# Dividing the attention context on three engines instead of one, with the q projection ahead of its transposes

**Profile.** One profiled execution on the slowest core, in us unless ns is written; L12 is line 12 of the kernel. 1 busy time (PEld: TensorE's weight loads), 2 busy tenths in 40 slices (PEclk: granted clock), 3 DMA queues, 4 the chain that ended last, 5 costly groups with the idle time before them and its releaser, 6 DMA issues.

```text
span 522.6 us, 12113 instructions
## 1 busy us (share of the span) xinstructions
PE 454.4 (87%) x3260; PEld 392.5 (75%) x3260; DVE 486.1 (93%) x3397; ACT 301.6 (58%) x607; POOL 335.7 (64%) x448
## 2 busy tenths in 40 slices
PE   5786689998989898989898999989898989699860
PEld 3545567887878797979787888878787979599860
DVE  2699999999999999999999999999999999984776
ACT  2534555665756656565667566656576565537452
POOL 4687554567676768585776767676767674726754
PEclk9966778999999999999999999999999999989995
DMA  7532100000000000000000000000000000000224
GB/s 238 168 95 81 41 1 1 2 2 2 3 0 3 2 1 1 2 2 1 3 1 2 1 2 3 1 2 1 2 3 1 1 2 2 3 0 1 82 81 161
DMA packets 12866, 13.05 MB, mean 25 GB/s; under 512 B 1152, under 2 KB 12672, under 8 KB 12800
## 3 DMA queue, kind: packets, MB, share of 16 engines
q1 hardware_dynamic: 12800, 12.29, 7.6%
HBM read 8.10 MB, written 4.19 MB: 24 GB/s over the span
## 4 chain that ended last, share of the span: by engine, by line
DVE 81%; PE 5%; issue 4%; DMA 3%; POOL 2%; ACT 2%; SPq 1%; DVEq 0%; POOLq 0%; ACTq 0%
DVE top L514 26%; DVE neg L520 20%; DVE kept L520 19%; DVE negmin L553 8%; DMA xres<-x_dram 3%; PE g_ps L924 2%; DVE st L540 2%; DVE xres L621 2%; DVE rden L569 1%; DVE mv L590 1%; SPq L275 1%; PE c_ps L1072 1%; PE s_ps L924 1%; DVE top L579 1%; DVE st L575 1%
## 5 line engine op out<-in xcount | busy, mean ns | idle before, releaser
L514 DVE MAX8 top<-neg 128x8 f32<-128x77 f32 x1024 | 149.2, 226 | 0.0
L520 DVE MATCH_REPLACE8 neg<-top,neg 128x77 f32<-128x77 f32 x512 | 107.8, 224 | 0.0
L520 DVE MATCH_REPLACE8 kept<-top,neg 128x77 f32<-128x77 f32 x512 | 107.0, 226 | 0.0
L378 POOL TENSOR_TENSOR neg<-neg,negmin 128x1232 f32<-128x1232 f32 x32 | 72.1, 2252 | 7.4 <-DVE negmin L553 7.4
L1042 PE MATMUL c_ps<-vbd,probT 128*128 128x51 f32 (+2 forms) x640 | 76.4, 277 | 0.0
L1042 PEld LDWEIGHTS c_ps<-vbd,probT 128*128 128x128 f32 (+1 forms) x640 | 76.3, 196 | 0.0
L668 ACT ACTIVATE probT<-pt_ps,escale 128x512 f32<-128x512 f32 x64 | 44.5, 699 | 36.5 <-PE pt_ps L886 36.5
L334 POOL TENSOR_SCALAR ve<-mv 128x1 f32<-128x1 f32 x64 | 16.8, 262 | 65.9 <-DVE mv L545 57.4
L352 POOL TENSOR_TENSOR xres<-xres,attn 128x256 f32<-128x256 f32 x32 | 23.5, 735 | 55.3 <-ACT attn L718 55.3
L886 PE MATMUL pt_ps<-ident,kept 128*128 128x128 f32 x320 | 50.5, 286 | 9.7 <-ACT kept L723 5.9
L973 PE MATMUL s_ps<-kbd,qT 64*128 64x154 f32 (+2 forms) x320 | 57.9, 410 | 0.8 <-ACT qT L801 0.8
(11 more groups left out here) (168 smaller groups left out, 1209.3 us busy)
## 6 DMA issues: line engine op xcount, KB each, us to landing
xres<-x_dram SPq DMA_DIRECT2D x16, 256.0 KB, 2.7
out_dram<-xres SPq DMA_DIRECT2D x16, 256.0 KB, 2.2
hpre<-w_ffn_dram SPq DMA_DIRECT2D x1, 2048.0 KB, 8.7
hpre<-w_attn_dram SPq DMA_DIRECT2D x1, 512.0 KB, 4.9
brow<-brows_dram SPq DMA_DIRECT2D x1, 384.0 KB, 4.4
hpre<-ctxT_dram SPq DMA_DIRECT2D x1, 308.0 KB, 3.1
wa<-w_attn_dram SPq DMA_DIRECT2D x1, 256.0 KB, 3.9
wa<-w_attn_dram SPq DMA_DIRECT2D x8, 32.0 KB, 2.8
```

The lines of the kernel that those rows point to most:

```text
L378: nc.gpsimd.tensor_tensor(neg[:, v], neg[:, v], negmin[:, v].rearrange("p (h o) -> p h o", o=1) .broadcast_to([P, H, NK]), ALU.add).then_i ...
L514: done = nc.vector.max(top[:, h], neg[:, u, h])
L520: done = nc.vector.match_replace(dst[:, u, h], top[:, h], neg[:, u, h], -BIG)
```

**Starting point.**

| | before |
|---|---|
| time, median of 3 runs | 524.41 us (523.03 to 524.95) |
| the profiled execution's own time | 524.31 us, span 522.6 us |
| VectorE (DVE) busy | 486.1 us, 93% |
| TensorE (PE) busy | 454.4 us, 87% |
| GpSimd (POOL) busy | 335.7 us, 64% |
| ScalarE (ACT) busy | 301.6 us, 58% |
| chain that ended last | DVE 81%, PE 5%, issue 4% |

**Reference program.**

```python
qh = split(q @ wq_w.T + wq_b); kh = split(k @ wk_w.T + wk_b); vh = split(v @ wv_w.T + wv_b)
scores = einsum('bhqd,bhkd->bhqk', qh, kh) / sqrt(16)
vals, idx = top_k(scores, 64)                 # of 77
probs = softmax(scores with only the 64 kept)
ctx = einsum('bhqk,bhkd->bhqd', probs, vh)
x = x + tanh(g_xattn) * (ctx @ wo_w.T + wo_b)
# _L0_ffn_ref: c = f*c + i*g over the batch, h = tanh(x @ wo.T + c @ uo.T + bo)
x = x + tanh(g_ffn) * ffn(layernorm(x))       # x: (4, 1024, 256) float32
```

**Patch.** ScalarE copies the 272 columns of the context, sums and denominators, from `c_ps` to a new tile `ctxs` in SBUF. VectorE's reciprocals read `ctxs` and stand behind the first four heads of its second removal round. GpSimd multiplies `ctxs` by the reciprocals into `ctxn`, behind its addition to the scores of the next tile. What reuses `c_ps` waits for ScalarE's copy and not for the multiply. On VectorE the cut of `top2` now comes directly behind the second MAX8 round, ahead of the statistics. TensorE runs the q projection ahead of the context's transposes.

```diff
--- before.py
+++ after.py
@@ -103,6 +103,7 @@
 
 FIRST_HEADS = 12
 BEFORE_STATS = 4
+BEFORE_SUMS = 4
 PART = (2, 2, 0, 1)
 SHARE = (4, 3, 1, 1)
 
@@ -168,6 +169,7 @@
         top2 = sb("top2", [P, H, 8])
         probT = sb("probT", [P, 2, KC, P])
         rden = sb("rden", [P, H])
+        ctxs = sb("ctxs", [P, H * (DH + 1)])
         ctxn = sb("ctxn", [P, 2, D])
         ctxnT = sb("ctxnT", [P, 2, KD, P])
         yhat = sb("yhat", [P, 2, D])
@@ -224,8 +226,8 @@
         min_in, top1_in, left_in, top2_in, top2_cut, kept_in = (
             sem("min_in"), sem("top1_in"), sem("left_in"), sem("top2_in"), sem("top2_cut"), sem("kept_in"))
         mag_in = sem("mag_in")
-        probT_ps, probT_in, ctx_ps, rden_in, ctxn_in = (
-            sem("probT_ps"), sem("probT_in"), sem("ctx_ps"), sem("rden_in"), sem("ctxn_in"))
+        probT_ps, probT_in, ctx_ps, ctxs_in, rden_in, ctxn_in = (
+            sem("probT_ps"), sem("probT_in"), sem("ctx_ps"), sem("ctxs_in"), sem("rden_in"), sem("ctxn_in"))
         ctxT_ps, ctxT_in, attn_ps, attn_in, biased, x2_in = (
             sem("ctxT_ps"), sem("ctxT_in"), sem("attn_ps"), sem("attn_in"), sem("biased"), sem("x2_in"))
         yhat_in, yT_ps, yT_in, yTl_in = sem("yhat_in"), sem("yT_ps"), sem("yT_in"), sem("yTl_in")
@@ -344,6 +346,15 @@
                     pool.wait_ge(wfh_in, n + 1)
                     nc.gpsimd.tensor_tensor(wfl[:, n], wf[:, n], wfh[:, n].bitcast(F32), ALU.subtract
                                             ).then_inc(wfl_in, 1)
+
+            def divide(s, v):
+
+                at_least(pool, ctxT_ps, s - 1)
+                pool.wait_ge(rden_in, s + 1)
+                nc.gpsimd.tensor_tensor(ctxn[:, v].rearrange("p (h d) -> p h d", d=DH),
+                                        ctxs[:].rearrange("p (h d) -> p h d", d=DH + 1)[:, :, 0:DH],
+                                        rden[:].rearrange("p (h o) -> p h o", o=1).broadcast_to([P, H, DH]),
+                                        ALU.mult).then_inc(ctxn_in, 1)
 
             def residual(s):
 
@@ -378,6 +389,8 @@
                     nc.gpsimd.tensor_tensor(neg[:, v], neg[:, v],
                                             negmin[:, v].rearrange("p (h o) -> p h o", o=1)
                                             .broadcast_to([P, H, NK]), ALU.add).then_inc(neg_in, 1)
+                if there(t - 1):
+                    divide(t - 1, 1 - u)
                 if there(t + 3):
                     s = t + 3
                     hold(pool, held, xhat_in, s + 1)
@@ -563,35 +576,30 @@
                     largest(top2, u, range(H)).then_inc(top2_in, 1)
                 if u == 0 and slot_is(i, IT):
                     sums(0)
-                cv = c_ps[:, 0:H * (DH + 1)].rearrange("p (h d) -> p h d", d=DH + 1)
-                if there(t - 1):
-                    at_least(dve, ctx_ps, t)
-                    nc.vector.reciprocal(rden[:], cv[:, :, DH]).then_inc(rden_in, 1)
+                if there(t):
+                    at_least(dve, top2_in, t + 1)
+
+                    nc.vector.memset(top2[:, :, DROP - 8:8], -BIG).then_inc(top2_cut, 1)
                 if there(t + 5):
                     s = t + 5
 
                     hold(dve, held, x_in, 16 * (i + 3 + u))
                     hold(dve, held, rstd1, s)
                     nc.vector.bn_stats(st1[:], xres[:, bass.ds(s, 1), :]).then_inc(ln1_stat, 1)
-                if there(t):
-                    at_least(dve, top2_in, t + 1)
-
-                    nc.vector.memset(top2[:, :, DROP - 8:8], -BIG).then_inc(top2_cut, 1)
-                if there(t - 1):
-                    s, v = t - 1, 1 - u
-
-                    at_least(dve, ctxT_ps, s - 1)
-                    at_least(dve, rden_in, s + 1)
-                    nc.vector.tensor_tensor(ctxn[:, v].rearrange("p (h d) -> p h d", d=DH), cv[:, :, 0:DH],
-                                            rden[:].rearrange("p (h o) -> p h o", o=1).broadcast_to([P, H, DH]),
-                                            ALU.mult).then_inc(ctxn_in, 1)
                 if there(t + 5):
                     hold(dve, held, ln1_stat, t + 6)
                     nc.vector.bn_aggr(mv1[:], st1[:]).then_inc(ln1_var, 1)
                 if there(t):
                     at_least(dve, probT_ps, 3 * (t - 1))
                     hold(dve, held, top2_cut, t + 1)
-                    take_out(kept, top2, u, range(H)).then_inc(kept_in, 1)
+                    take_out(kept, top2, u, range(BEFORE_SUMS))
+                if there(t - 1):
+                    at_least(dve, ctxs_in, t)
+                    at_least(dve, ctxn_in, t - 1)
+                    nc.vector.reciprocal(rden[:], ctxs[:].rearrange("p (h d) -> p h d", d=DH + 1)[:, :, DH]
+                                         ).then_inc(rden_in, 1)
+                if there(t):
+                    take_out(kept, top2, u, range(BEFORE_SUMS, H)).then_inc(kept_in, 1)
                 if u == 1 and slot_is(i, IT):
                     finish(0)
 
@@ -690,6 +698,13 @@
                         a = nc.scalar.activation(gate_in[:, 2, m * 2 * P:(m + 1) * 2 * P], src, ACT.Tanh,
                                                  bias=col[:, 4, m:m + 1])
                 a.then_inc(gate_done, 1)
+
+            def context(s):
+
+                if there(s):
+                    at_least(act, ctxn_in, s)
+                    at_least(act, ctx_ps, s + 1)
+                    nc.scalar.activation(ctxs[:], c_ps[:, 0:H * (DH + 1)], ACT.Copy).then_inc(ctxs_in, 1)
 
             def state_high(k):
 
@@ -764,6 +779,8 @@
                     exps(i, u, (1, 2))
                 if u == 1 and there(k, IT):
                     gate(k, 1)
+                if u == 1:
+                    context(t - 1)
                 if there(t + 4):
                     s = t + 4
                     at_least(act, xT_ps, s - 1)
@@ -776,6 +793,8 @@
                     hold(act, held, rstd2, s + 1)
                     nc.scalar.activation(yhat[:, u:u + 1], xres[:, bass.ds(s, 1), :], ACT.Identity,
                                          bias=nm2[:], scale=rs2[:]).then_inc(yhat_in, 1)
+                if u == 0:
+                    context(t - 1)
                 if u == 0 and there(i - 1, IT):
                     state_high(i - 1)
                 if u == 0 and there(k, IT) and not slot_is(i, IT):
@@ -1030,7 +1049,7 @@
                     s, v = t - 1, 1 - u
                     b = i // IB if u == 1 else (i - 1) // IB
 
-                    at_least(pe, ctxn_in, s)
+                    at_least(pe, ctxs_in, s)
                     if u == 1:
                         at_least(pe, q_in, i + 2, IT)
                     else:
@@ -1051,17 +1070,9 @@
                         if not own_banks(k):
                             at_least(pe, gate_done, 4 * k + 2)
                         gate(k, 2, (0, 1))
-                if there(t - 1):
-                    s, v = t - 1, 1 - u
-                    at_least(pe, attn_in, s)
-                    at_least(pe, ctxn_in, s + 1)
-                    for m in range(KD):
-                        last = nc.tensor.transpose(o_ps[:, m * P:(m + 1) * P], ctxn[:, v, m * P:(m + 1) * P],
-                                                   ident[:])
-                    last.then_inc(ctxT_ps, 1)
                 if u == 0 and there(i + 1, IT):
                     at_least(pe, xT_in, 2 * i + 4)
-                    at_least(pe, ctxn_in, t, T)
+                    at_least(pe, ctxs_in, t, T)
                     at_least(pe, gate_done, 4 * k)
                     if slot_is(i, -1):
                         pe.wait_ge(wqo_come, 16 + 16 * H // 2)
@@ -1073,6 +1084,14 @@
                                       xT[:, kk].rearrange("p u n -> p (u n)"), start=(kk == 0),
                                       stop=(kk == KD - 1))
                     last.then_inc(q_ps, 1)
+                if there(t - 1):
+                    s, v = t - 1, 1 - u
+                    at_least(pe, attn_in, s)
+                    at_least(pe, ctxn_in, s + 1)
+                    for m in range(KD):
+                        last = nc.tensor.transpose(o_ps[:, m * P:(m + 1) * P], ctxn[:, v, m * P:(m + 1) * P],
+                                                   ident[:])
+                    last.then_inc(ctxT_ps, 1)
                 if u == 1 and there(t + 2):
                     masks(i, 1)
                 if u == 1 and there(k + 1, IT) and not slot_is(i, IT):
```

**Forecast.** VectorE bounds the steady part; 3 to 9 us saved, against a loop of about 28.3 us making VectorE wait 8 us, a little won back in the fill. Likeliest 530 us, range 517 to 537.

**After the run.** The edit cost 5.0% of the run time.

The changed kernel takes 549.81 us (median of 4 runs, 549.04 to 552.71) against 524.68 us before, a ratio of 1.050 with a 95% interval of 1.047 to 1.052: 5% slower, where 1% slower was forecast (530 us, and at most 537). The profiled execution took 552.71 us with a span of 551.0 us. It is the longest of the four, 2.9 us above the median, so sums over its trace come out somewhat above the difference of the medians.

A forecast was written before the change was run, and what follows sets the result against it.

The forecast's parts named there:

- The loop: Division behind GpSimd's addition, through projection and yT to the next addition: about 28.3 us a pair against VectorE's 27.72.
- the projection's start: TensorE's output projection after GpSimd's division: at about 262.9 instead of 261.16, 1.7 us late.
- GpSimd's idle time: Ahead of the instruction after GpSimd's yTl: 0.67 us idle absorbs half the lateness, leaving the addition about 0.6 us late.
- elsewhere than forecast: VectorE was to wait for GpSimd's addition once 1.2 us of slack went: 0.6 us a pair, some 13 pairs, 8 us.
- TensorE's own work is not the limit: TensorE in the steady part: 26.2 us of work a pair plus 0.65 us for the exposed copy does not bound.
- winning a little back in the fill: At the kernel's start: a little of VectorE's 8 us of waiting is won back; no separate size given.
- The saving: VectorE without the 383 ns multiply in 32 slots: only 0.1 to 0.3 us a slot saved, 3 to 9 us in all.
- TensorE's order: q ahead of the context's transposes on TensorE: q fills the 1.5 us in which TensorE used to wait.

**Why the direction was right and the size was wrong.**

**The main cause.** GpSimd divides the context behind its 2.25 us addition to the next tile's scores. The context comes late, TensorE's output projection with it, and through ScalarE's copies and GpSimd's own work the lateness returns to the next addition: a closed loop that takes longer than VectorE's work. TensorE's wait in this loop also drops its clock to half in most pairs. With the division placed ahead of the addition in every second slot, and the reciprocals early enough for it, the kernel took 526.2 us, against 549.8 us for the change and 524.7 us before.

**The loop: forecast at 28.3 us a pair, measured at 28.55 us.** The prediction followed the lateness from the division over the projection and yT to the next addition, against 27.72 us of VectorE's work. It put the projection's start 1.8 us behind the addition's end; the trace has 1.67 us (272.19 to 273.86). It let 0.67 us of GpSimd's idle time absorb a part, and that idle time is indeed used up. With TensorE's clock held up by three useless products in its wait, nine of ten pairs took 28.54 to 28.58 us. In one turn of that kernel yTl, the step by which the lateness reaches GpSimd, came 1.4 us late against the addition where 1.3 us were forecast (21.18 us behind it and not 19.80 us), and the stretch from yTl to the next addition got 0.57 us shorter (7.35 us for 7.92 us) and not 0.67 us. The mechanism was right and the term 0.25 us a pair too small: in ten pairs the loop costs 286.18 - 277.25 = 8.9 us, where 6 us were counted. VectorE does wait, but elsewhere than forecast: in the kernel with the clock held up it never waited for the addition between 60 and 480 us, and 10.8 us in all for the residual that holds the attention's output.

**The step that failed: "TensorE's own work is not the limit".** The prediction checked TensorE's work at its speed in the trace before (26.2 us a pair, plus 0.65 us for a copy now exposed) and left it at that. It counted neither what the longer wait does to the clock, nor that the loop passes through TensorE, so that each microsecond it loses lengthens the turn. TensorE now waits 1.86 us for the context and 0.53 us for its copy, where one wait of 1.5 us stood before, and in 7 of 10 pairs the granted clock fell to half, that is from 2.4 to 1.2 GHz, some microseconds on. Projection, transposes, masks and scores then took 1.44 + 0.63 + 0.57 + 2.59 us in place of the 1.13 + 0.38 + 0.37 + 1.77 us that they take at full clock, 1.6 us more, and such a pair took 30.2 us and not 28.6 us (five of the seven; the other two took 30.8 and 31.7 us). Ten pairs took 299.21 us; with three useless products in the wait the clock stayed at 1.00 and they took 286.18 us. So 13.0 us of the 22.0 us that ten pairs lost hang on the clock and 8.9 us on the loop. In whole runs the filled kernel took 540.1 us, at a ratio to the kernel before of 1.030 against 1.050; its fill is itself 2 us longer than the changed kernel's (the mark of the first pair is at 114.85 and not at 113.03 us). That is still above the 537 us that were the most forecast, though its clock never fell in the ten pairs. So the ends were mis-sized too: the forecast counted on winning a little back in the fill, where the changed kernel lost 1 us, and the three pairs behind the ten and the drain cost the changed kernel another 5.5 us.

The Trainium skill, in "TensorE: Matmul & The Clock Gate", section "HAM oscillation — how this bites in real kernels", tells of a kernel whose waits between groups of products drop the clock each time, so that the next group starts slow and the transition is paid again and again; the traces here agree in part, with 0.60 as the mean clock behind the wait, but with 7 falls in 10 pairs and not one in each.

**The saving: forecast at 0.1 to 0.3 us a slot, measured at none.** The multiply of 383 ns left VectorE. But from the end of the second MAX8 group to the first head of the second removal round it was 0.79 us before (272.11 to 272.90) and is 0.68 us after (267.84 to 268.52), since the cut, the statistics (428 ns now, 371 ns before) and their aggregate wait for one another where the PSUM instructions used to stand between them. The reciprocal, now inside the round, moves the following heads by 0.15 us. The sum is 0.04 us worse. In the run with the division ahead of the addition, where VectorE bounds again, a pair takes 27.84 us against 27.73 us before, and the kernel is 0.3% slower than before (interval 0.0 to 0.7%). So even with the loop open this form of the change gave nothing back.

**TensorE's order.** q ahead of the transposes was taken to fill a part of the wait, and does. With the old order on top of the change, the wait was 3.57 us and the kernel took 571.1 us.

**What stays open.** Which pairs keep the clock (three of ten, at the same wait of 1.85 us) I can't tell from these traces. With the multiply back on VectorE, reading the copy in SBUF, the kernel took 555.3 us in one run. In that run the multiply took 826 ns on average, a pair took 29.5 us even where the clock stayed at 1.00, and the clock fell in six of ten pairs. That the longer multiply makes these 29.5 us is likely, but no run took it away alone.

**What to carry to other kernels.**

When work moves to an engine off the critical path, find its place in that engine's order and follow the result round until it comes back to the same instruction; if the round takes longer than the bounding engine's work, it becomes the period, whatever the busy shares say. Where the round passes through TensorE, price a longer wait twice, once as a wait and once as products at half clock behind it: the fill of the kernel before already showed the two together (waits of 1.9 to 3.3 us, in stretches with a mean clock of 0.74 to 0.81). An instruction that overlaps its neighbours gives back less than its duration: read the start-to-start times around it, not its length.

**What the runs showed of the hardware that I had not expected.**

In the changed kernel the clock fell in 7 of 10 pairs behind a wait of 1.84 to 2.14 us plus one of 0.53 us; it did not fall behind one of 1.52 us in the kernel before (mean 1.00 over 277 us), nor behind 0.47 us plus 0.53 us with the three filler products (mean 1.00 over 286 us). With the multiply back on VectorE it fell behind 1.53 us plus 0.53 us (mean 0.53 from 158.4 to 162.0 us), though not in every such pair.

VectorE's multiply of 256 columns by a broadcast reciprocal took 383 ns from PSUM and 0.46 us from SBUF, but with both operands in SBUF beside GpSimd's addition it took up to 2.25 us and ended some 0.28 us behind it. The Trainium skill, in "SBUF — State Buffer", section "SBUF: two separate sides", has VectorE and GpSimd share one pair of ports under a lock held for a whole instruction, which a VectorE instruction needs when two of its inputs lie in SBUF and GpSimd reads SBUF; the trace agrees. In the changed kernel MAX8 and MATCH_REPLACE8, which also ran beside these additions, kept their 225 and 224 ns (226 and 224 ns before).
